# Edge passes of a graph network: indices read in place, fewer head copies, relu on ScalarE, per-head sums turned back by few columns

### Which function is being tuned?

```python
# L0 (pass e0, kind "sum")
messages = segment_sum(nodes[src] @ W_msg.T + b_msg, dst)
# L1 (pass e1, kind "attn", 8 heads)
alpha = einsum(q[dst], k[src] + e) / sqrt(C)
ex = exp(alpha - segment_max(alpha, dst)[dst])
out = segment_sum((v[src] + e) * ex / segment_sum(ex, dst)[dst], dst)
# L2 (pass e2, kind "soft": a softmax of its own for every channel)
m = relu(node_feats[src] + edge_feats) + 1e-07
ex = exp(m - segment_max(m, dst)[dst])
agg = segment_sum(m * ex / segment_sum(ex, dst)[dst], dst)
# L3 (passes e3 and e4, kind "gat", 2 heads, self loops)
e = leaky_relu(a_s[src] + a_d[dst], 0.2)
p = exp(e - segment_max(e, dst)[dst])
out = segment_sum(h[src] * p / segment_sum(p, dst)[dst], dst)
```

### Which lines change?

- GpSimd takes the gather's indices straight from `src`; the copies of them by VectorE are gone, and GpSimd's edge loop is unrolled over all 98 groups.
- The running maximum is kept in one line of four groups, so that the last value of a group is already the head of the next; a copy is left only where the line wraps, once in four groups.
- In the per-channel pass (e2) ScalarE makes the relu, one group ahead, where VectorE did; the 1e-07 is added after the pass, in the mask step over the nodes. TensorE makes the sources two groups ahead instead of one.
- In e1, e3 and e4 the sums and maxima that are alike within a head are turned back by matmuls with one column per head, where they were transposed at full width.
- Some scratch tiles of the start share memory with tiles of the passes.

```diff
-        idx = sb("idx", [P, RING, CH], U32)
...
-        U = sb("U", [P, 2, GE + 1])
+        U = sb("U", [P, 1 + RING * GE])
+        U_IN = [U[:, 1 + r * GE:1 + (r + 1) * GE] for r in range(RING)]
+        U_EX = [U[:, r * GE:(r + 1) * GE] for r in range(RING)]
+        U_END = [U[:, (r + 1) * GE:(r + 1) * GE + 1] for r in range(RING)]
...
-            def body(x):
-                g, s = x.g, x.s
-                if past(g, RING):
-                    pool.wait_ge(SEM[e, "expanded"], g - RING + 1)
-                pool.wait_ge(SEM[e, "idx_here"], g + 1)
-                pool.sem_inc(gate_pool, 1)
+            if e == "e0":
+                pool.wait_ge(loaded["src"], LOADS["src"])
+            for x in map(Group, range(GROUPS)):
+                if past(x.g, RING):
+                    pool.wait_ge(SEM[e, "expanded"], x.g - RING + 1)
                 for j in range(CH):
+                    c = x.g * CH + j
                     pool.indirect_dma_start(rows_in[:, x.r, j, 0:k], None, table_d[e], bass.IndirectOffsetOnAxis(
-                        ap=idx[:, x.r, j:j + 1], axis=0)).then_inc(SEM[e, "rows_here", x.r], 16)
-
-            stream(pool, body)
...
-                back = [num[:, s, :]] + ([den[:, s, :]] if kind != "sum" else [])
-                mm = transposes(OUT_BANK[kind], back)
+                mm = transposes(OUT_BANK[kind], [num[:, s, :]])
+                if kind == "soft":
+                    mm = transposes(OUT_BANK[kind] + 1, [den[:, s, :]])
+                elif kind != "sum":
+                    mm = of_heads(OUT_BANK[kind] + 1, 0, den[:, s, :])
                 mm.then_inc(SEM[e, "turned"], 1)
+            n_heads = {"attn": HEADS1, "gat": HEADS3}.get(kind, 1)
+            one_of_head = w("ident").rearrange("p (h x) -> p h x", h=n_heads)[:, :, 0]
+
+            def of_heads(b, at, x):
+                for j in range(CH):
+                    a = at + j * n_heads
+                    mm = pe.matmul(bank(b)[:, a:a + n_heads], x[:, j * P:(j + 1) * P], one_of_head, start=True,
+                                   stop=True)
+                return mm
...
-                transposes(MAX_BANK, [U[:, s, 0:GE], score[:, s, :]]).then_inc(SEM[e, "max_turned"], 1)
+                of_heads(MAX_BANK, 0, U_EX[x.r])
+                of_heads(MAX_BANK, CH * HEADS3, score[:, s, :]).then_inc(SEM[e, "max_turned"], 1)
...
+                if kind == "soft":
+                    sources(Group(1))
...
-                if kind in ("sum", "soft") and more:
+                if kind == "sum" and more:
                     sources(x.by(1))
+                if kind == "soft" and below(g, GROUPS - 2):
+                    sources(x.by(2))
...
+            step("s.minus").tensor_scalar(minus_live[:, :], deg[:, :], 0.0, -1.0, ALU.is_gt, ALU.mult).then_inc(
+                whole_done, 1)
...
-            def copy_idx(x):
-                g, s, u = x.g, x.s, x.u
-                if past(g, RING):
-                    dve.wait_ge(SEM[e, "rows_here", x.r], 16 * CH * x.v)
-                nc.vector.tensor_copy(idx[:, x.r, :], src[:, bass.ds(g * CH, CH)]).then_inc(SEM[e, "idx_here"], 1)
...
-            def messages(x):
-
-                g, s = x.g, x.s
-                dve.wait_ge(SEM[e, "expanded"], g + 1)
-                if past(g, 2):
-                    dve.wait_ge(SEM[e, "x"], g - 1)
-                    dve.wait_ge(SEM[e, "pv"], g - 1)
-                nc.vector.tensor_scalar(score[:, s, :], bank(V_BANK + s), 0.0, 1e-7, ALU.max, ALU.add).then_inc(
-                    SEM[e, "scored"], 1)
...
-                if past(g, 2):
-                    if kind == "gat":
-                        dve.wait_ge(SEM[e, "max_turned"], g - 1)
-                if past(g, 1):
-                    nc.vector.tensor_copy(U[:, s, 0:1], U[:, 1 - s, GE:GE + 1]).then_inc(SEM[e, "u_head"], 1)
-                else:
-                    nc.vector.memset(U[:, s, 0:1], LOW).then_inc(SEM[e, "u_head"], 1)
-                init = U[:, 1 - s, GE:GE + 1] if past(g, 1) else LOW
-                nc.vector.tensor_tensor_scan(U[:, s, 1:GE + 1], a, flag_b[:, x.r, :], init, ALU.max,
-                                             ALU.add).then_inc(SEM[e, "u"], 1)
-                dve.wait_ge(SEM[e, "u_head"], g + 1)
+                if kind == "gat" and past(g, RING):
+                    dve.wait_ge(SEM[e, "max_turned"], g - RING + 1)
+                if x.r == 0:
+                    head = U[:, 0:1]
+                    if past(g, 1):
+                        nc.vector.tensor_copy(head, U_END[RING - 1]).then_inc(SEM[e, "u_head"], 1)
+                    else:
+                        nc.vector.memset(head, LOW).then_inc(SEM[e, "u_head"], 1)
+                init = U_END[(x.r - 1) % RING] if past(g, 1) else LOW
+                nc.vector.tensor_tensor_scan(U_IN[x.r], a, flag_b[:, x.r, :], init, ALU.max, ALU.add).then_inc(
+                    SEM[e, "u"], 1)
+                if x.r == 0:
+                    dve.wait_ge(SEM[e, "u_head"], x.v + 1)
                 dve.wait_ge(SEM[e, "u"], g + 1)
                 if past(g, 2):
                     dve.wait_ge(SEM[e, "clipped"], 2 * (g - 1))
-                nc.vector.tensor_tensor(xd[:, s, :], U[:, s, 0:GE], a, ALU.subtract).then_inc(SEM[e, "x"], 1)
+                nc.vector.tensor_tensor(xd[:, s, :], U_EX[x.r], a, ALU.subtract).then_inc(SEM[e, "x"], 1)
...
+            def messages(x):
+
+                g, s = x.g, x.s
+                act.wait_ge(SEM[e, "expanded"], g + 1)
+                if past(g, 2):
+                    act.wait_ge(SEM[e, "x"], g - 1)
+                    act.wait_ge(SEM[e, "pv"], g - 1)
+                nc.scalar.activation(score[:, s, :], bank(V_BANK + s), ACT.Relu).then_inc(SEM[e, "scored"], 1)
...
-                small = PS[:, MAX_BANK * BANK:(MAX_BANK + 2) * BANK].rearrange(
-                    "p (k c h x) -> p k c h x", k=2, c=CH, h=HEADS3)[:, :, :, :, 0]
+                small = bank(MAX_BANK, 2 * CH * HEADS3).rearrange("p (k c h) -> p k c h", k=2, c=CH)
...
-                    small = bank(b + 1).rearrange("p (c h x) -> p c h x", c=CH, h=h)[:, :, :, 0]
+                    small = bank(b + 1, CH * h).rearrange("p (c h) -> p c h", c=CH)
...
+                if kind == "soft" and below(g, GROUPS - 1):
+                    messages(x.by(1))
...
+            if kind == "soft":
+                messages(Group(0))
...
-                nc.vector.scalar_tensor_tensor(R[:, tiles, 0:D], R[:, tiles, 0:D], -1.0, live_rows(tiles, D),
-                                               ALU.mult, ALU.mult).then_inc(part_done[b], 1)
+                nc.vector.scalar_tensor_tensor(R[:, tiles, 0:D], R[:, tiles, 0:D], 1e-7,
+                                               live_rows(tiles, D, minus_live), ALU.subtract, ALU.mult).then_inc(
+                    part_done[b], 1)
```

More of the change, by code:

```diff
@@ L124 @@
         ("s.lo", 1), ("s.hi", 1), ("s.lof", 1), ("s.hif", 1), ("e0.edges", 0),
-        ("s.deg_out", 1), ("s.live", 1),
+        ("s.deg_out", 1), ("s.live", 1), ("s.minus", 1),
         ("s.within", 2), ("s.total", 2), ("s.total_out", 1), ("s.run", 1), ("s.end", 1), ("s.end2", 1), ("s.end3", 1),
@@ L226, in gnn @@
         live = sb("live", [P, TILES])
+        minus_live = sb("minus_live", [P, TILES])
         slot = sb("slot", [P, TILES], U32)
@@ L297, in gnn @@
         TABLES = len(PARTS) * 16
-        gate_pool = sem("gate_pool")
         gate_sp = sem("gate_sp")
@@ L312, in gnn @@
             kind = KINDS[e]["kind"]
-            for n in ["idx_here", "expanded", "num", "turned", "evac"] + USED[kind]:
+            for n in ["expanded", "num", "turned", "evac"] + USED[kind]:
                 SEM[e, n] = sem(f"{e}_{n}")
@@ L380, in gnn @@
         z = [sb(f"z{k}", [P, TILES]) for k in range(8)]
-        We_f = sb("We_f", [K_ATTR, 2 * D])
-        We_hi, We_mid, We_lo = (sb(f"We_{n}", [K_ATTR, 2 * D], BF16) for n in BIAS_PART)
+        We_f = score[0:K_ATTR, 0, 0:2 * D]
+        We_hi, We_mid, We_lo = (xd[0:K_ATTR, 0, n * D:(n + 1) * D].bitcast(BF16) for n in range(3))
         We_kv = sb("We_kv", [K_ATTR, 2 * D], BF16)
@@ L460, in edges_gpsimd @@
             k = KINDS[e]["row"]
-            def body(x):
-                g, s = x.g, x.s
-                if past(g, RING):
-                    pool.wait_ge(SEM[e, "expanded"], g - RING + 1)
-                pool.wait_ge(SEM[e, "idx_here"], g + 1)
-                pool.sem_inc(gate_pool, 1)
+            if e == "e0":
[3 more added lines that the diff above has]
+                    pool.wait_ge(SEM[e, "expanded"], x.g - RING + 1)
                 for j in range(CH):
+                    c = x.g * CH + j
                     pool.indirect_dma_start(rows_in[:, x.r, j, 0:k], None, table_d[e], bass.IndirectOffsetOnAxis(
-                        ap=idx[:, x.r, j:j + 1], axis=0)).then_inc(SEM[e, "rows_here", x.r], 16)
-            stream(pool, body)
+                        ap=src[:, c:c + 1], axis=0)).then_inc(SEM[e, "rows_here", x.r], 16)
```

(14 more changed lines are left out.)

### What does the profiler show before the change?

How to read it: one execution, slowest core, us unless ns; L and a number is a source line. 1 busy time by engine, 2 the same in 40 slices (tenths; PEclk the granted TensorE clock), 3 DMA queues, 4 the chain that set the end, 5 groups by cost and what they waited for, 6 DMA issues and landing times. The chain is left out here.

```text
span 3740.4 us, 64268 instructions
## 1 busy us (share of the span) xinstructions
PE 2341.4 (63%) x14265; PEld 1908.3 (51%) x14265; DVE 2785.0 (74%) x4350; ACT 1624.6 (43%) x3227; POOL 2392.1 (64%) x2164
## 2 busy tenths in 40 slices
PE   2443336699999956665555464666666346666663
PEld 2333324566666633555555354666665346666653
DVE  4444444389999954699999646999999369999993
ACT  1111103255555533455555423555555135555551
POOL 6777751467777750577777517777775377777752
PEclk9999998689999978777777767999999679999996
DMA  7555550367878740476667507887776268788861
GB/s 240 127 128 127 126 111 12 115 188 225 226 214 225 218 121 1 135 200 194 195 198 200 154 28 198 207 208 210 208 206 182 61 186 209 209 206 209 209 173 42
DMA packets 668323, 620.13 MB, mean 166 GB/s; under 512 B 75730, under 2 KB 574994, under 8 KB 667738
## 3 DMA queue, kind: packets, MB, share of 16 engines
q1 hardware_dynamic: 312986, 225.80, 24.5%
q0 software_dynamic: 88336, 220.66, 21.5%
q10 hardware_dynamic: 266928, 172.84, 15.0%
HBM read 436.19 MB, written 183.01 MB: 166 GB/s over the span
## 5 line engine op out<-in xcount | busy, mean ns | idle before, releaser
L469 POOL DMA_INDIRECT rows_in<-e_table,idx x1568 | 1809.3, 1154 | 760.5 <-issue 516.9
L1008 ACT ACTIVATE clip<-xd 128x512 f32<-128x512 f32 x784 | 486.2, 620 | 209.9 <-DVE xd L906 208.3
L1031 ACT ACTIVATE rows_out<-PS 128x512 f32<-128x512 f32 x490 | 290.6, 593 | 626.3 <-PE PS L640 605.3
L925 DVE TENSOR_TENSOR_SCAN den<-rw,den,pw 128x512 f32<-128x512 f32 x388 | 496.5, 1280 | 3.2 <-PE PS L640 3.2
L600 PE MATMUL PS<-W,rows_in 128*128 128x128 f32 x784 | 241.8, 308 | 406.8 <-DVE one_hot L851 216.3
L925 DVE TENSOR_TENSOR_SCAN num<-rw,num,pv 128x512 f32<-128x512 f32 x388 | 489.1, 1261 | 0.0
L469 POOL DMA_INDIRECT rows_in<-in_x,idx x392 | 391.0, 997 | 132.5 <-issue 113.1
L640 PE MATMUL PS<-W,num 128*128 128x128 f32 x1960 | 372.9, 323 | 34.0 <-ACT rows_out L1031 16.3
L900 DVE TENSOR_TENSOR_SCAN U<-score,U,marks_b 128x512 f32<-128x512 f32 x291 | 371.9, 1278 | 0.0
L995 ACT ACTIVATE qx<-PS 128x512 f32<-128x512 f32 x196 | 117.7, 600 | 562.0 <-PE PS L601 547.4
L600 PEld LDWEIGHTS PS<-W,rows_in 128*128 128x128 f32 x784 | 120.7, 154 | 452.2 <-DVE one_hot L851 319.5
(11 more groups left out here) (244 smaller groups left out, 4749.0 us busy)
## 6 DMA issues: line engine op xcount, KB each, us to landing
marks_b<-marks_d SPq DMA_DIRECT2D x294, 256.0 KB
win<-e_window SPq DMA_DIRECT2D x1176, 64.0 KB
e_out<-rows_out ACTq DMA_DIRECT2D x196, 268.0 KB
e_out<-rows_out ACTq DMA_DIRECT2D x98, 512.0 KB
e_out<-rows_out ACTq DMA_DIRECT2D x98, 272.0 KB
e_out<-rows_out ACTq DMA_DIRECT2D x98, 256.0 KB, 2.6
rows_in<-e_table,idx POOLq DMA_INDIRECT x1568
A<-in_ea SPq DMA_DIRECT2D x98, 256.0 KB, 4.8
```

Of the source, the lines that this page charges most:

```text
L469: pool.indirect_dma_start(rows_in[:, x.r, j, 0:k], None, table_d[e], bass.IndirectOffsetOnAxis(ap=idx[:, x.r, j:j + 1], axis=0)).then_inc( ...
L925: nc.vector.tensor_tensor_scan(out[:, s, :], rw[:, s, :], x, init, ALU.mult, ALU.add).then_inc(SEM[e, n], 1)
L1008: nc.scalar.activation(clip[:, n, :], xd[:, s, :], ACT.Relu, scale=sign).then_inc(SEM[e, "clipped"], 1)
L1031: nc.scalar.activation(rows_out[:, s, :, 0:D], bank(b).rearrange("p (c d) -> p c d", d=D), ACT.Copy).then_inc(SEM[e, "evac"], 1)
```

### What were the times without the change?

| | us |
|---|---|
| median of 3 runs | 3747.5 |
| lowest, highest | 3744.06, 3749.06 |
| span of the profiled execution | 3740.4 |
| VectorE busy in it (share of span) | 2785.0 (74%) |
| GpSimd busy | 2392.1 (64%) |
| TensorE matmul busy | 2341.4 (63%) |
| ScalarE busy | 1624.6 (43%) |

### What was expected?

VectorE was taken to pace the four softmax passes, with GpSimd's gathers just behind in e2. 40 us from e1, e3 and e4 plus 27 from e2 made 67, so 3680 us; near 3625 if stretches ease, 3832 at the slower end.

### What happened to the run time?

New time over old: 1.2178, so slower.

The changed kernel takes 4573.6 us (median of 4 runs, 4564.4 to 4582.0) against 3747.95 us before (4 runs): ratio 1.2178, 95% interval 1.2128 to 1.2229. It is 22% slower.

The account below looks back on a forecast made before the run.

Parts of the forecast that it names:

- its shorter turns count too: In e1, TensorE's shorter turns also shorten the path, as it was busy 344 of 350 us; e1 booked at 18 us.
- the saved copies: In e1, e3 and e4, index and head copies taken off VectorE save 0.11 us a group, 11 us a pass.
- The way to a slower end: In e2, one gather in four waits for another 1.28 us scan: 125 us less 40, 3832 us; slower given 0.05.
- the 27 booked: In e2, a third of the 80 us taken off VectorE is gained, since GpSimd's gathers stand just behind.

Follow-up runs that it names:

- e2: Not a run: the per-channel softmax pass of the kernel; 583.1 us before, 578.6 us in the changed kernel.
- e1: Not a run: a softmax pass of the kernel with per-head sums and maxima; 632.4 us before, 1074.4 us in the changed kernel.
- e3: Not a run: a softmax pass of the kernel with per-head sums and maxima; 619.6 us before, 812.2 us in the changed kernel.
- e4: Not a run: a softmax pass of the kernel with per-head sums and maxima; 621.4 us before, 814.2 us in the changed kernel.

### Why was the prediction wrong?

**The cause.** The kernel became 22% slower because TensorE got half its clock, or little more, in e1, e3 and e4, and at that clock it is the slowest engine of these passes. The turns of per-head sums and maxima by 2 or 8 columns, put alone into the kernel before, gave 4581.6 us against 3741.05; the rest of the change without them gave 3676.7. With the same number of matmuls over 128 columns the clock was 1.00 in these passes and the kernel took 3714.8 us: more work in each matmul, 859 us less time than the changed kernel. With its turns by few columns left in, and twelve transposes a group that nobody reads added beside them, e3 went from 812.2 to 604.9 us as the clock went from 0.55 to 1.00. The granted clock was 0.98 before and 0.50 after in e1, 0.92 and 0.55 in e3. What it is in these turns that keeps the clock low stays open. Two windows show the trap: e1 starts at 0.50 in both kernels, with TensorE busy nearly all of the time. Here are 750 to 760 and 770 to 780 us, first before and then after the change (us, busy us and instructions of PE, PEld, DVE, ACT, POOL, clock, DMA share, GB/s):

```profile
750.00:760.00 10.00, 10.00 (x29) 5.10 (x29) 6.06 (x10) 4.26 (x8) 4.00 (x5) 0.50 0.42 120
770.00:780.00 10.00, 10.00 (x62) 6.82 (x61) 9.60 (x15) 4.44 (x10) 5.27 (x7) 1.00 0.62 170
```

```profile
750.00:760.00 10.00, 10.00 (x29) 4.72 (x27) 5.97 (x8) 3.10 (x6) 4.58 (x5) 0.50 0.46 126
770.00:780.00 10.00, 10.00 (x39) 6.42 (x37) 6.07 (x8) 2.84 (x6) 4.69 (x4) 0.50 0.43 129
```

In the first both ran 29 matmuls at 0.50. In the second both show TensorE busy for 10 of 10 us, once with 62 matmuls and once with 39. The kernel before had been given the full clock some 40 us into the pass; the changed one never was, and took 10.96 us a group (1074.4 / 98) in place of 6.45. The Trainium skill, page "TensorE: Matmul & The Clock Gate", section "Part 1: The HAM clock gate", has a table of two states, 1.2 and 2.4 GHz; this trace agrees, with 0.50 and 1.00.

**The step that failed.** The prediction read from TensorE's 344 busy us in 350 of e1 that "its shorter turns count too", and so booked a gain of 18 us for e1, where by its count the saved copies alone were worth 11; for e3 and e4 it had no term for TensorE at all. It took a turn by few columns for a shorter turn, and the clock for a property of the pass. Neither held: e1 took 442 us more, e3 and e4 193 us more each. The turn is not shorter, because eight f32 matmuls with eight weight loads replace four transposes. Two rows show it near full clock, the turns by 8 columns in e1 with twelve unread transposes beside them (clock 1.00) and the transposes of the kernel before (0.98), with count, busy us and mean ns of one:

```profile
L648 PE MATMUL PS<-W,den 128*128 128x8 f32 x424 | 60.9, 217 | 0.0
```

```profile
L640 PE MATMUL PS<-W,den 128*128 128x128 f32 x252 | 38.7, 277 | 0.0
```

That is 0.29 us for a turn of two matmuls (60.9 / 212) against 0.15 for a transpose (38.7 / 252). With matmuls over 128 columns the doubled count cost 43.4 us of e1 at a clock of 1.00 (649.2 us against 605.8). So even without the clock the step had the wrong sign in e1. And the clock depends on what TensorE is given: 344 of 350 us busy at 0.98 meant that TensorE had no room for a clock of one half, which was the row that should have warned. In e3 it was busy for 308 of 450 us at 0.92 before, and for 420 of 420 at 0.55 after.

**The way to a slower end.** The prediction named one: a gather in four that waits for another of VectorE's scans in e2, with 3832 us in all. e2 became 4.5 us shorter, so that did not happen; the loss came from an engine that the prediction had relieved.

**What was right.** With the turns at full width, the rest of the change gave 3676.7 us, 64 us less than before in the same comparison (3741.05), where the prediction had summed 67 with the turns. That these sums lie so close is luck: e2 gave 5.4 us of the 27 booked, and the other passes more than was booked. e3 and e4 gave 15.4 and 17.6 us, where 11 each were booked for the saved copies, and e1 gave 26.6. In e1 the clock rose some 40 us into the pass both before and with the turns at full width, so an earlier rise is not the reason; what the parts of the change gave there was not separated.

**e2, mis-sized.** The prediction booked a third of the 80 us that VectorE was relieved of, 27 us, because GpSimd's gathers stand just behind and were to get a little shorter. The direction was right, and the size was 5.4 us (583.1 to 577.7 with the turns at full width): the gathers hardly got shorter. GpSimd shows 316.9 us busy and 81.4 us of issue in 400 us of e2 there. With two of its four gathers left out, e2 fell from 577.7 to 490.4 us and VectorE was busy for 291 of 300 us. The relu is off VectorE, and the time turned into a wait for the sums that TensorE turns back late, since TensorE waits for gathered rows first. The gathers' stretches stayed: one took 1.19 us on average in e2 before and 1.17 in the changed kernel, where an unstretched one takes 0.94. Four of 1.17 with 0.30 us of issue each are 5.9 us, which is what a group of e2 took there (578.6 / 98). That VectorE's scans stretch them was read from how the starts lie, and was not tried. The Trainium skill, page "SBUF — State Buffer", section "SBUF: two separate sides", has a port pair that VectorE and GpSimd hold in turn; no run here shows that this pair is at work.

### What carries over to other kernels?

Before matmuls over many columns are replaced by matmuls over few, read the granted clock of the stretch and ask whether the pass could live with half of it: here e1 needed 344 of 350 us of TensorE at a clock of 0.98, so there was no room, and the turns by few columns alone made the kernel 841 us slower, where the whole change was to bring 67. Count what the new form issues, too: one f32 transpose became two matmuls with a weight load each, 311 to 326 ns each for 2 columns against 383 for 128, in one stretch at a clock of 0.55. And where two engines are both full, as VectorE and GpSimd in e2, relieving one gave next to nothing: 0.82 us a group was taken off, 0.05 came back.

### What did the runs show of the hardware?

TensorE can show busy in 350.00 of 350 us and still be granted 0.50 of its clock for a whole pass of 1074 us. Work that nobody reads can make a pass faster: twelve transposes a group, added to the few-column turns, took e3 from 812.2 to 604.9 us as the clock went from 0.55 to 1.00. It was not so with three a group in e1, where the clock stayed at 0.50 and the pass took 1104.9 us; with twelve there the clock was 1.00 and the pass took 760.0.
